# Attention's scores by groups of heads, its turned rows, decays and keys through DRAM, and row statistics moved to the second SwiGLU

## What was changed

- The rows of the attention's input, turned in the gates stage anyway, are stored to DRAM and loaded a tile at a time; the norm, turn and copy of a tile in the attention loop go.
- The cumulated decays (a high and a low part) and exp of them, repeated for the 16 columns of each head, are stored to DRAM at the end of the gates stage and loaded a tile at a time. The exponent of the score mask, with ln(beta) in it, comes from three fp32r products and one for the mask, where one fp32 product of a DU tile made by POOL stood.
- The turns of Kb (k times beta) and Qg (q times exp(g)) go; DVE multiplies the turned q by the loaded exp(g). The keys for the state are scaled on POOL, go to DRAM and come back laid out by groups of heads.
- Heads are grouped so that products with the states and the values take 32 rows and 32 columns at a time; the copy of the middle state into a wide block tile goes, and the output products take 64 columns each instead of 16. The copies of y are four of 128 columns per half, not two of 256.
- The row statistics of X after attention are taken in the loop for the first twelve tiles only, the other twenty in the second SwiGLU.
- The orders of the engines in a slot change; the output projection comes one slot earlier, so there are 40 slots and not 42.

```diff
+        B.xT_dram = nc.dram_tensor("turned_scratch", (KD, P * NT * P), F32, kind="Internal")
+        B.g_dram = nc.dram_tensor("decay_scratch", (2, NT * NH * P), F32, kind="Internal")
+        B.eg_dram = nc.dram_tensor("faded_scratch", (NT, NH * HD * P), F32, kind="Internal")
+        B.Kd_dram = nc.dram_tensor("key_scratch", (NT, P * DM), F32, kind="Internal")
...
-        if run == 0 and m >= 2 and b + AHEAD < NBLK:
-            first_stats(v, own, B, S, b + AHEAD, m - 2)
+        if m >= 2 and b + AHEAD < NBLK:
+            first_stats(v, own, B, S, run, b + AHEAD, m - 2)
...
 def gates_sync(e, B, M, S, run):
...
+    for b in range(NBLK):
+        e.wait_ge(S.a_xt, 2 * b + 2)
+        for k in range(KD):
+            turned = bass.AP(tensor=B.xT_dram, offset=k * P * NT * P + b * 512, ap=[[NT * P, P], [1, 512]])
+            e.dma_start(turned, M.XT[b % 2][k]).then_inc(S.xt_out[b % 2], 16)
     taps_store(e, B, M, S)
+    for part, ready, src in ((0, 1, M.g_hiT), (1, 2, M.g_loT)):
+        e.wait_ge(S.a_g_rows, ready)
+        rows = bass.AP(tensor=B.g_dram, offset=part * NT * NH * P, ap=[[P, P], [P * P, 4], [1, P]])
+        e.dma_start(rows, src.rearrange("p (c n) -> p c n", c=4)).then_inc(S.g_out, 16)
+    e.wait_ge(S.a_g_rows, 3)
+    for c in range(4):
+        each = bass.AP(tensor=B.eg_dram, offset=c * P * HD * P, ap=[[HD * P, P], [P, HD], [1, P]])
+        e.dma_start(each, bcast_mid(M.egT[:, c * P:(c + 1) * P], HD)).then_inc(S.g_out, 16)
+    for i in range(2):
+        e.wait_ge(S.xt_out[i], 32 * NBLK // 2)
...
+    for ready, count, out, src in ((S.a_parts, 1, bank[4], M.g_hi), (S.a_parts, 2, bank[5], M.g_lo), (S.a_g, 1, bank[0], M.eg)):
+        pe.wait_ge(ready, count)
+        for c in range(4):
+            i = pe.transpose(out[:, c * P:(c + 1) * P], src[:, c * P:(c + 1) * P], B.ident)
+        i.then_inc(S.a_g_ps, 1)
+    pe.wait_ge(S.a_faded, 1)
+    nb = M.nb_sum.rearrange("p (t g r e) -> p r t g e", g=G2, r=4, e=2)
+    out = bank[1][:].rearrange("p (t g e q) -> p q t g e", g=G2, e=2, q=4)
+    for q in range(4):
+        for r in range(4):
+            i = pe.matmul(out[SUB * r:SUB * r + SUB, q], B.ident[:, SUB * q:SUB * q + SUB], nb[:, r],
+                          start=True, stop=True)
+    i.then_inc(S.a_nb_ps, 1)
...
+    hi, lo = M.g_hi.bitcast(F32R), M.g_lo.bitcast(F32R)
+    v.tensor_copy(by_row(hi, 0), by_group(M.g_sb, 0))
+    seq(v.tensor_copy(by_row(hi, 1), by_group(M.g_sb, 1)))
+    v.tensor_tensor(M.nb_sum, M.lnb, M.g_sb, ALU.subtract).then_inc(S.a_parts, 1)
+    v.tensor_tensor(by_row(lo, 0), by_group(M.g_sb, 0), by_row(M.g_hi, 0), ALU.subtract)
+    v.tensor_tensor(by_row(lo, 1), by_group(M.g_sb, 1), by_row(M.g_hi, 1), ALU.subtract).then_inc(S.a_parts, 1)
+    v.wait_ge(S.a_cum, 2)
+    v.tensor_tensor(w1[:, 0:NG], bank[1][:], M.lnb, ALU.add).then_inc(S.a_faded, 1)
+    v.wait_ge(S.a_nb_ps, 1)
+    seq(v.tensor_copy(M.nb[0].bitcast(F32R), bank[1][:]))
+    v.tensor_tensor(M.nb[1].bitcast(F32R), bank[1][:], M.nb[0], ALU.subtract)
...
-SLOTS = NT + LAG_OUT + 1
+SLOTS = NT + LAG_OUT
...
+    def turned_in(t):
+        if t >= 2:
+            e.wait_ge(S.p_vg, t - 1)
+        src = bass.AP(tensor=B.xT_dram, offset=t * P, ap=[[NT * P, P], [P * NT * P, KD], [1, P]])
+        e.dma_start(M.xT[t % 2].rearrange("p (k n) -> p k n", k=KD), src).then_inc(S.p_in[t % 2], 16)
+
...
+        if t >= 2:
+            e.wait_ge(S.f_d, t - 1)
+            e.wait_ge(S.f_qgt, t - 1)
+        for part in range(2):
+            rows = bass.AP(tensor=B.g_dram, offset=part * NT * NH * P + t * NH * P, ap=[[512, 4], [1, 512]])
+            e.dma_start(M.G[t % 2][4 * part:4 * part + 4, :], rows).then_inc(S.f_in[t % 2], 16)
+        src = bass.AP(tensor=B.eg_dram, offset=t * NH * HD * P, ap=[[P, P], [P * P, G2], [1, P]])
+        e.dma_start(M.egT[t % 2].rearrange("p (g n) -> p g n", g=G2), src).then_inc(S.f_in[t % 2], 16)
+
+    def keys_out(t):
+        e.wait_ge(S.p_kd, t + 1)
+        dst = bass.AP(tensor=B.Kd_dram, offset=t * P * DM, ap=[[SUB, P], [SUB * P, 8], [1, SUB]])
+        e.dma_start(dst, M.Kd_tok[t % 2].rearrange("p (n c) -> p n c", n=8)).then_inc(S.k_out[t % 2], 16)
+
+    def keys_in(t):
+
+        e.wait_ge(S.k_out[t % 2], 16 * (t // 2 + 1))
+        if t >= 2:
+            e.wait_ge(S.k_in[t % 2], 64 * (t // 2))
+        if t >= 7:
+            e.wait_ge(S.s_b, 2 * (t - 6))
+        for r in range(4):
+            src = bass.AP(tensor=B.Kd_dram, offset=t * P * DM + 8192 * r, ap=[[SUB, SUB], [1024, 8], [1, SUB]])
+            dst = M.Kd[t % 7][SUB * r:SUB * r + SUB, :].rearrange("p (n c) -> p n c", n=8)
+            e.dma_start(dst, src).then_inc(S.k_in[t % 2], 16)
 
     def pair_in(m):
         e.wait_ge(S.i_out[0], 64 * (m + 1))
...
+    for n in range(-1, SLOTS):
+        at(turned_in, n + 1)
+        at(decays_in, n)
+        at(keys_out, n - 1)
+        at(keys_in, n - 2)
         at(within_out, n - LAG_FORM)
...
     def decays(t):
-        pe.wait_ge(S.f_du, t + 1)
+
+        pe.wait_ge(S.f_in[t % 2], 48 * (t // 2 + 1))
         if t > 0:
             pe.wait_ge(S.f_at, t)
-        pe.matmul(bank[0][:], B.after, M.DU, start=True, stop=False)
+        ends = (B.ident_r, M.nb[0][:, t * NH:(t + 1) * NH].bitcast(F32R)), (B.ident_r, M.nb[1][:, t * NH:(t + 1) * NH].bitcast(F32R))
+        pe.matmul(bank[0][:], B.group_r[0:8, :], M.G[t % 2][0:8, :].bitcast(F32R), start=True, stop=False)
+        for ident, nb in ends:
+            pe.matmul(bank[0][:], ident, bcast_last(nb, SUB), start=False, stop=False)
         pe.matmul(bank[0][:], B.ident_r, B.unseen_r.unsqueeze(1).to_broadcast([P, NH, SUB]), start=False, stop=True).then_inc(S.f_d, 1)
...
     def within(t):
         pe.wait_ge(S.f_e, t + 1)
-        pe.wait_ge(S.f_mv, t + 1)
-        pe.wait_ge(S.f_kbt, t + 1)
...
         for g in range(G2):
-            for r in range(4):
-                for q in range(4):
-                    mm = pe.matmul(bank[r][SUB * q:SUB * q + SUB, g * P:(g + 1) * P],
-                                   M.KbT[SUB * r:SUB * r + SUB, g * P + SUB * q:g * P + SUB * q + SUB],
-                                   M.MV[SUB * r:SUB * r + SUB, (4 * g + q) * P:(4 * g + q + 1) * P], start=True, stop=True)
+            for q in range(4):
+                for r in range(4):
+                    rows = slice(SUB * r, SUB * r + SUB)
+                    mm = pe.matmul(kk[g][rows, q * P:(q + 1) * P], M.KT[rows, g * P + SUB * q:g * P + SUB * q + SUB],
+                                   M.MV[rows, (4 * g + q) * P:(4 * g + q + 1) * P], start=True, stop=True)
         mm.then_inc(S.f_kk, 1)
 
     def apply(t):
...
         if half == 0:
             pe.wait_ge(S.u_wt, t + 1)
-            pe.wait_ge(S.s_wide0, t + 1)
+            if t == 0:
+                pe.wait_ge(S.zero, 1)
+            else:
+                pe.wait_ge(S.s_x, 2 * t)
         else:
-            pe.wait_ge(S.s_wide2, t + 1)
-        X = M.wide[0] if half == 0 else M.wide[2]
+            pe.wait_ge(S.s_x, 2 * t + 1)
+        X = M.S0[t % 2] if half == 0 else M.X1
         for s in range(2):
             q = 2 * half + s
             for g in range(G2):
-                i = pe.matmul(bank[6][SUB * q:SUB * q + SUB, g * P:(g + 1) * P], M.WT[:, g * P + SUB * q:g * P + SUB * q + SUB],
-                              X[:, (2 * s + g) * P:(2 * s + g + 1) * P], start=False, stop=(g == G2 - 1), skip_group_check=True)
+                for r in range(4):
+                    rows = slice(SUB * r, SUB * r + SUB)
+                    i = pe.matmul(bank[6][rows, (2 * q + g) * SUB:(2 * q + g + 1) * SUB], M.WT[rows, g * P + SUB * q:g * P + SUB * q + SUB],
+                                  X[rows, (2 * s + g) * SUB:(2 * s + g + 1) * SUB], start=False, stop=(s == 1 and g == 1), skip_group_check=True)
...
-            else:
...
             for g in range(G2):
-                for c in range(4):
-                    at_c = g * P + SUB * c
-                    i = pe.matmul(bank[6 + s][SUB * c:SUB * c + SUB, g * SUB:(g + 1) * SUB], M.Kd[t % 7][SUB * q:SUB * q + SUB, at_c:at_c + SUB],
-                                  M.yq[t % 2][q][SUB * q:SUB * q + SUB, at_c:at_c + SUB], start=True, stop=True)
+                for r in range(4):
+                    rows = slice(SUB * r, SUB * r + SUB)
+                    i = pe.matmul(bank[6][rows, DM + (2 * s + g) * SUB:DM + (2 * s + g + 1) * SUB],
+                                  M.Kd[t % 7][rows, (4 * g + q) * SUB:(4 * g + q + 1) * SUB],
+                                  own_columns(M.y[t % 2], q, g, r)[rows], start=True, stop=True)
         i.then_inc(S.s_b, 1)
 
     def outputs(t):
...
-        for h in range(NH):
+        for g in range(G2):
+            for e in range(2):
+                for q in range(4):
+                    at_n = ((2 * g + e) * 4 + q) * SUB
+                    o = bank[5][SUB * q:SUB * q + SUB, g * P:(g + 1) * P].rearrange("p (r e d) -> p e r d", e=2, d=HD)[:, e]
```

(154 more changed lines are left out.)

295 lines of the change are left out of this document (106 added, 189 removed).

## The computation

```python
x = x + 0.5 * swiglu(layernorm(x), w_gate, w_up, w_down)      # first SwiGLU
x = x + attn(layernorm(x), Wq, Wk, Wv, Wg, Wo, Wb, Wa, ...)   # the stage of the change
x = x + 0.5 * swiglu(layernorm(x), w_gate, w_up, w_down)      # second SwiGLU, same weights
x = x + 0.5 * binary_linear(layernorm(x))
x = x + long_convolution(layernorm(x))
...
# attn: B, T = 2, 2048 rows of D = 256; H = 16 heads of K = 16; chunks of C = 64
q = l2norm((x @ Wq).reshape(Bb, Tt, H, K)) / np.sqrt(K)
k = l2norm((x @ Wk).reshape(Bb, Tt, H, K))
v, gate = x @ Wv, x @ Wg
beta = jax.nn.sigmoid(x @ Wb)
decay = -jnp.exp(A_log)[None, None, :] * jax.nn.softplus(x @ Wa + dt_bias)
v = v * beta_h; k_beta = k * beta_h
g = jnp.cumsum(decay, axis=-1)                     # within a chunk
L = jnp.where(tril, jnp.exp(g[..., :, None] - g[..., None, :]), 0.0)
P = jnp.where(strict, jnp.einsum('bhncd,bhnmd->bhncm', k_beta, k) * L, 0.0)
Ainv = jnp.eye(C) + P; Pk = P
for _ in range(int(np.ceil(np.log2(C))) - 1):
    Pk = Pk @ Pk
    Ainv = Ainv + Pk @ Ainv
v = Ainv @ v
k_cumdecay = Ainv @ (k_beta * jnp.exp(g)[..., None])
def step(S, inp):                                  # over the chunks
    attn = jnp.where(tril, jnp.einsum('bhck,bhmk->bhcm', q_i, k_i) * L_i, 0.0)
    v_new = v_i - kcd_i @ S
    o_i = q_i * jnp.exp(g_i)[..., None] @ S + attn @ v_new
    S_new = S * jnp.exp(g_last)[..., None] + jnp.einsum('bhck,bhcd->bhkd', k_i * jnp.exp(g_last - g_i)[..., None], v_new)
o = o * jax.lax.rsqrt(jnp.mean(o * o, axis=-1, keepdims=True) + 1e-05) * norm_w
o = o * jax.nn.silu(gate)
return o.reshape(Bb, Tt, D) @ Wo
```

## Baseline

| what | value |
|---|---|
| median of 3, lowest to highest | 1331.66 us, 1327.06 to 1335.44 |
| span of the profiled execution | 1324.3 us |
| busy PE, DVE, POOL, ACT in the span | 1095.8, 914.5, 764.6, 599.8 us |
| attention stage, about | 216 to 910 us |
| bytes moved by DMA | 70.97 MB |

### One profiled run, no edit

The page is one execution under the profiler, slowest core; times in us unless marked ns, Lnnn a source line. Parts: engine busy times, 40 slices in busy tenths (PEclk is TensorE's granted clock), DMA queues, the critical chain, the costliest instruction groups (busy, mean ns, idle before and its releaser), DMA issues. The chain is left out here.

```text
span 1324.3 us, 38881 instructions
## 1 busy us (share of the span) xinstructions
PE 1095.8 (83%) x15690; PEld 756.8 (57%) x15690; DVE 914.5 (69%) x2426; ACT 599.8 (45%) x1517; POOL 764.6 (58%) x807
## 2 busy tenths in 40 slices
PE   3999985767888888888888887667999989699978
PEld 2888752334455555555554555545888866245456
DVE  3877653278778878887787787823666526799953
ACT  2344353334556656665665665454334334111143
POOL 3666504775778778877786883343666527510045
PEclk9999987777999999999998997786999989799979
DMA  9000000112222222223222222110000013845002
GB/s 250 1 1 1 1 21 8 32 33 65 66 51 59 66 51 48 61 66 66 49 61 61 49 50 66 35 35 1 1 1 1 0 39 85 237 132 160 1 32 96
DMA packets 192722, 70.97 MB, mean 54 GB/s; under 512 B 139296, under 2 KB 187808, under 8 KB 192544
## 3 DMA queue, kind: packets, MB, share of 16 engines
q1 hardware_dynamic: 190944, 65.86, 20.4%
q10 hardware_dynamic: 1600, 2.62, 0.6%
HBM read 43.03 MB, written 21.23 MB: 49 GB/s over the span
## 5 line engine op out<-in xcount | busy, mean ns | idle before, releaser
L1670 DVE TENSOR_TENSOR delta_tmp<-delta_PR 128x30 f32<-128x30 f32 (+14 forms) x480 | 176.3, 367 | 7.3
L1672 DVE TENSOR_TENSOR delta_PR<-delta_PR,delta_tmp 128x30 f32<-128x30 f32 (+14 forms) x480 | 169.1, 352 | 13.5
L1772 POOL TENSOR_TENSOR delta_rs<-delta_rs_work,minus_half 128x32 f32<-128x32 f32 x32 | 175.3, 5477 | 2.7
L1523 ACT ACTIVATE delta_wide<-delta_S 32x128 f32<-32x128 f32 x256 | 78.6, 307 | 47.1 <-DVE delta_S L1694 43.9
L1249 PE MATMUL psum<-both_w_in,delta_xT_t 128*128 128x512 f32 x128 | 85.3, 801 | 17.4 <-DVE delta_Kn L1626 15.8
L1823 POOL TENSOR_TENSOR delta_o_rs<-delta_o_work,minus_half 128x16 f32<-128x16 f32 x32 | 96.3, 3010 | 2.7
L501 POOL TENSOR_TENSOR ffn_H<-ffn_hid,ffn_H 128x512 fp32r<-128x512 f32 x48 | 61.7, 1292 | 59.6 <-DVE ffn_H L467 59.6
L501 POOL TENSOR_TENSOR first_H<-first_hid,first_H 128x512 fp32r<-128x512 f32 x48 | 61.7, 1292 | 53.6 <-DVE first_H L467 53.6
L1322 PE MATMUL psum<-delta_T,delta_pad 128*32 128x128 f32 x2048 | 78.5, 294 | 4.8 <-DMA delta_T<-inverse_scratch 4.6
L1349 PE MATMUL psum<-delta_wide,delta_WT 128*32 128x128 f32 x512 | 43.7, 290 | 45.0 <-ACT delta_wide L1523 45.0
L1322 PEld LDWEIGHTS psum<-delta_T,delta_pad 128*32 128x32 f32 x2048 | 69.3, 119 | 7.3 <-DMA delta_T<-inverse_scratch 6.4
(11 more groups left out here) (273 smaller groups left out, 2889.7 us busy)
## 6 DMA issues: line engine op xcount, KB each, us to landing
within_scratch<-delta_PT SPq DMA_DIRECT2D x128, 64.0 KB, 1.9
delta_PR<-within_scratch SPq DMA_DIRECT2D x16, 512.0 KB, 3.6
inverse_scratch<-delta_PR SPq DMA_DIRECT2D x16, 512.0 KB, 2.6
delta_T<-inverse_scratch SPq DMA_DIRECT2D x128, 64.0 KB, 2.3
space_T<-taps_scratch SPq DMA_DIRECT2D x8, 1024.0 KB, 5.5
X<-taps_scratch SPq DMA_DIRECT2D x8, 1024.0 KB, 8.8
X<-in_x SPq DMA_DIRECT2D x32, 128.0 KB, 9.9
late_X<-X SPq DMA_DIRECT2D x64, 64.0 KB, 2.0
```

The source lines that it names most:

```text
L1523: i = a.activation(states(wide)[rows, :, SUB * c:SUB * c + SUB], states(X)[rows, :, :], ACT.Copy)
L1670: i = v.tensor_tensor(t3, column.to_broadcast([P, j, n_after]), row.to_broadcast([P, j, n_after]), ALU.mult)
L1672: i = v.tensor_tensor(after, after, t3, ALU.add)
L1772: seq(g.tensor_tensor(M.rs, M.rs_work, B.minus_half[:], ALU.pow))
```

## Timing with the edit

The edit saved 3.6% of the run time.

The changed kernel takes 1285.07 us (median of 4, 1276.97 to 1288.97), against 1331.47 us; the ratio is 0.9636, 95% interval [0.9584, 0.9688]; times 1331 us, that is 48 us less. The forecast was 1274 us with a range of 1235 to 1315 us. The profiled execution took 1283.27 us and spans 1281.5 us.

What follows compares the result with a forecast made beforehand. It took DVE as the attention slot's floor, near 15.3 us, 16.6 with waits. 1331.7 us less 83 in attention plus 27 given back made about 1276; it predicted 1274 us, range 1235 to 1315.

Steps and rivals of the forecast that it cites:

- the reason that the prediction gave first: Attention stage: PE loses 9.6 us per eight slots waiting for the widened state; ACT's middle-state copy costs 9.7 us, taken out.
- TensorE's work, forecast 2.3 us less per slot: Attention slot: 2.3 us less PE work, with output products cut from 128 instructions (11.5 us per eight slots) to a quarter.
- almost 2 us less a slot: Attention slot: ACT and POOL each lose almost 2 us of work.
- DVE as the floor of a slot, with 1.3 us of waits: Attention slot: DVE's work hardly changes, near 15.3 us; with 1.3 us of waits left the slot becomes 16.6 us.
- The gain in attention: Attention stage: 2.4 us less in 32 slots, 77 us, plus 6 us for one slot fewer and a shorter tail.
- What is given back: Added cost: 25 us in the gates stage for stores and small copies, 2 us for statistics in the second SwiGLU.
- The term of 17 us: End of gates stage: storing exp(g) repeated 16 times, 4 MB at 250 GB/s, takes 17 us behind the last gate work.
- The way to a slower end: Attention: busier sync queue delivers inverse or keys late, slot stays 19 us, time about 1350 us; chance of slower 0.06.
- its own sum: Whole kernel: 1331.7 - 83 + 27, about 1276 us, beside the stated forecast of 1274 us.

## Review

### Why the prediction was right in its size, and where its steps missed

**The main cause of the gain (48 us by the ratio, 42.8 us in the two profiles) is the attention stage, 71.1 us shorter (684.9 to 613.8 us), less 27.3 us that pass before its first product; and the largest part of the 71.1 us that a run shows is the ACT copy of the middle state that no longer stands between DVE and TensorE.** With that one copy put back into the changed kernel, the stage was 40.0 us longer and the kernel 42 us slower by the ratios (1321.18 us). That this copy matters, the reason that the prediction gave first, is so shown. How its price comes about is shown in part. A slot is one round of the pipeline, a tile further; the means that follow for full slots are over 23 of them in the middle of the stage, with all work present. A full slot grew from 16.8 to 18.3 us, of which 0.5 us is more waiting by TensorE (1.2 us for the copy, while the wait of 0.6 us for the inverse vanished) and 1.0 us is TensorE's own work, at a mean granted clock of 0.88 where it was 0.95. With both copies back the granted clock was 0.94 and the slot still 18.2 us, so the lower clock alone doesn't explain the longer slot.

- *Taking out the other copy of the state.* The prediction named the middle one alone. That was right in size: with the wait for the copy of the first state put back as well, the kernel took 1326.28 us, 1 us more by the ratios (3 less to 5 more by the intervals). In 23 full slots TensorE waited 37.2 us for that copy, and its wait for DVE's masked state fell from 26.0 to 2.5 us. Not all of it was hidden: TensorE's waits together grew by 11.4 us there, and its work shrank by 14.4 us at the higher granted clock (0.94, not 0.88).
- *Was it the order?* The change also moves POOL's 5.5 us root behind the fading of the state, and DVE's next state from step 28 of the solve to step 19. The prediction took no gain from it. These moves alone, in the kernel before, made it 0.4% slower (1333.85 us): DVE then waited 10.3 us in 152 us for the root. Whether they help once the rest of the change is in place is not shown.
- *TensorE's work, forecast 2.3 us less per slot.* This term was mis-sized. TensorE's busy time per slot fell by 1.0 us, from 15.9 to 14.9. The output products did fall, from 1.44 to 0.66 us. But the score products, of which the prediction says nothing and which its sum takes to be as cheap as before, went from 1.23 to 2.01 us a slot, the largest rise of any group; the rest of the missing 1.3 us isn't taken apart. The score products had gone from each group of 32 rows to all four groups of 32 columns; now rows and columns are the same group, four places of the array instead of sixteen. The starts speak for it: four products on the four places begin within 20 ns, and the next four on the same places 109 ns after the first, where fours on other places began 33 ns apart. Still it is argued, as the order of the products and the PSUM banks changed too and no run changed the places alone. The Trainium skill (TensorE: Matmul & The Clock Gate, Part 3: Packing small matmuls, Measured speedup vs the span model) gives a speedup of 3.07 times for four small products placed on distinct row groups and 10.6 times for sixteen on all row and column groups. This trace goes the same way with its 2.01 and 1.23 us, by a smaller factor, 1.6. For the other two engines the forecast was almost 2 us less a slot: in the full slots ACT's work fell by 1.6 us and POOL's by 2.3 us.
- *DVE as the floor of a slot, with 1.3 us of waits.* Nearly right as a number: DVE's work is 15.1 us of a slot of 16.9 us, where 15.3 and 16.6 us were forecast (in the full slots it is 15.3 of 16.8 us). The 1.3 us of waits came from no row, so that they fit is partly luck. As a mechanism it is only half of it. With 0.9 us more of score products per slot the kernel was 22 us slower (12 to 31 by the intervals), so TensorE's work counts too. With 0.6 us more of DVE's work in twenty slots the kernel was 12 us slower (3 to 21). No engine is full; their waits for one another close the circle, and work put on either engine reaches the end in part.
- *The gain in attention.* 77 us for 32 slots and 6 us for the ends were forecast, 83 us in all, and 71.1 us measured. The slot's own gain was right: 2.4 us forecast, and a full slot went from 19.2 to 16.8 us. The step that missed is the multiplication by 32. Of the 31 intervals between outputs, 23 with all work present gave 54.3 us; the other eight, seven of them at the end, where no new tile enters, gave 9.4 us and not 19; the ends gave 7.4 us and not 6. The 31 us that the copy doesn't explain weren't taken apart by a run; less work on TensorE is a part of it, at the price that the added products show, and how large a part stays open.
- *What is given back.* 25 us in the gates stage and 2 us in the second SwiGLU were forecast; 27.3 us came ahead of attention's first product, and 1.0 us behind attention, less than the same stretch differs between profiles (418.8 to 423.2 us), so the 2 us are neither shown nor refuted. The term of 17 us for the repeated exp of the decays held: the load behind it was issued 17.2 us after the stores began. With the values stored once and repeated by the load, attention's first product came 15.0 us earlier and the stage itself was as long as before, at 1268.03 us for the whole. POOL had passed the barrier at 225.86 us; it is SyncE that waits, as its program issues attention's first load only when the stores have landed, at 243.92 us. The Trainium skill (DMA: Bandwidth & Descriptors, Anatomy of one DMA — SWDGE (gpsimd) path) says that a semaphore wait of a DMA happens on the issuing sequencer before dispatch. This trace, with SyncE as the issuer, agrees: TensorE sat idle 24.66 us until that load had landed.
- *The way to a slower end.* The added traffic of the queue was to deliver the inverse or the keys late. A little of it came: TensorE waits 8.6 us in nine slots for the inverse, where before its weight loads waited 0.4 us in 152 us. Whether the traffic or the shorter slot makes the inverse late is not shown; with the copy of the middle state back and the same traffic, this wait was gone. No wait for the keys shows. The slot shrank all the same.

So the time was 11 us above the forecast of 1274 us (9 above its own sum, which gives 1276), and the range held it. The attention term alone missed by 12 us (83 against 71).

### What to carry to other kernels

A copy between two engines that stands in a recurrence can cost its whole length in each round or more, though the copying engine is busy only about 61 per cent of the time: here 1.2 us of copy made a slot 1.5 us longer. A like copy a step away, where the reader has another wait, cost 1 us in the whole kernel. Look at the granted clock beside the waits: a third of that 1.5 us was waiting, the rest was the reader's own work at a lower granted clock. Put back or take out one such link before judging by busy shares. Values repeated for a convenient layout were cheaper here repeated by the load that needs them, as the store was the last thing ahead of a stage: its first product came 15.0 us earlier and the stage was no longer.

### What was not expected

- Sixty-four TensorE instructions of one shape (32 rows by 32 columns, 128 wide, fp32) took 1.23 us in one placement and 2.01 us in another. Their mean durations hardly differ (282 and 274 ns); only the overlap does.
- With one ACT copy put back, TensorE's projection of values and gate, whose work hadn't changed, went from 774 to 1012 ns a product, at a granted clock of 0.88 and not 0.95. With a second copy back it was 726 ns at 0.94. What makes the granted clock differ between these runs stays open.
- A much higher DMA load in the attention stage (0.26 to 0.46 of the engines' time, 59 to 96 GB/s) left the trips of the scores to DRAM nearly as short: 1.9 and then 2.1 us to landing for the scores, 2.6 and then 3.1 us for the inverse.
